# Layer 3's bias product of a dense FFN: one pass over 18 stacked rows of high and low parts, and a fill tile that moves to a later stage

## The chip, the cores and the metric

The kernel runs on one core of one Trainium2 chip. The metric is the device time of one execution, in microseconds, as the median of several runs.

## The reference, cut to what matters

`x` is 128 batches of 128 tokens with 128 features. The network has two layers, each a graph part followed by an FFN part with experts, all with a residual sum and layer norm around them. The change lies in the FFN of the first layer. It has six experts, the two best of each token count, and every expert is computed for every token:

```python
h1 = relu(einsum('bsd,edh->bseh', features, expert_w1) + expert_b1)
h2 = relu(einsum('bseh,ehf->bsef', h1, expert_w2) + expert_b2)
expert_out = einsum('bsef,efo->bseo', h2, expert_w3) + expert_b3
sel = take_along_axis(expert_out, top_i[:, :, :, None], axis=2)
combined = sum(sel * routing_weights[..., None], axis=2)
```

The weight of an expert for a token (zero for four of the six) is called its mask here. Since the mask is not negative, the kernel multiplies it into layer 2 before the relu, sums layer 3 over the experts in one PSUM bank, and adds the biases of layer 3 as one more product: `expert_b3` (6 rows of 128) times the masks (6 rows, one column for each token).

## The kernel before, in words

The program is a list of blocks. In a block each engine has its own instruction list, written by hand, with semaphores between them; all engines meet at a barrier where a block ends. The SyncE queue (SP) issues nearly all DMAs. Tensors are carved from SBUF stage by stage, and those of a stage are given back when it ends.

The blocks that the change touches, in order of time:

- The first block (line 291) loads the inputs. GpSimd (POOL) also fills a tile, `fill` (128 partitions of 4x132 values), with zeros and row numbers, at lines 308 to 313. The tile lives to the end of the program, since `fill` is not carved but taken once at line 144.
- The mask block (line 919) comes after the router (lines 837 to 914) and the choice of the two experts (line 771). TensorE turns the masks (line 925), ScalarE (ACT) copies four of the six from PSUM (line 931) and VectorE (DVE) two (line 937), and SP writes them to the DRAM scratch `mask_dram` in 4 DMAs (line 945). SP waits for them, and the block ends.
- The expert block (line 961) runs over 32 groups of 512 tokens. In a group TensorE takes six steps, one for each expert `e`: `layer2(e)`, `layer1(e + 3)` and `layer3(e - 2)`, where numbers beyond the group belong to the next or the last one. Each is a `product` of three matmuls (lines 253 to 255), which work on float32r operands: a value is split into a high and a low part, and low by high, high by low and high by high are summed. In step 1 the bias product of the group before (`biases3`, line 1042) follows, in step 3 the four turns back (`turn_back`, line 1048). `biases3` is one matmul in plain float32: weights `b3rows` (6 rows), moving operand `Y[0:6]` of the group, where SP has put the group's mask rows over data that are no longer needed (line 996). SP loads them at the start of a group, after `ys_low` of that group, and then the six masks, each broadcast to 128 partitions (line 1002) into one of three tiles, as soon as `mixed_ready` frees it.
- The splitting is done by the other engines: ACT has `relu1` (line 1084), `high1` (1091), `high2` (1097), `high_y` (1101) and `keep_out` (1106); POOL has `low_y` (1131) and `low1` (1137); DVE has `mix` (1165), `low2` (1171), `add` (1176) and the statistics (200).
- The graph block of the second layer (line 1212) loads the LSTM weights (line 1233), and SP issues 72 DMAs that write `fill` to `rows_dram` (line 1235). Nothing in this block waits for them.

The lines on which the working rests most:

```python
nc.tensor.matmul(psO[v][:, :], b3rows[0:E0, :], Y[0:E0, cols(g)], start=False, stop=True)   # L1045
...
def product(dst, w_high, w_low, x_high, x_low, start, stop):
    nc.tensor.matmul(dst, w_low, x_high, start=start, stop=False)                           # L253
    nc.tensor.matmul(dst, w_high, x_low, start=False, stop=False)                           # L254
    return nc.tensor.matmul(dst, w_high, x_high, start=False, stop=stop)                    # L255
```

Of the kernel before, what the change touches and what calls it, by code (L numbers as in the profile page):

```python
# [112 lines left out]
def build(nc, xT, small, edges, ids, ffn0, lstm, ffn1, out):  # L113
    ctx = ExitStack()
    with ctx:
# [27 lines left out]
        ids_sb = sb("ids_sb", [P, B + 2 * NQ], I32)  # L143
        fill = sb("fill", [P, NQ, ROW])
        NT = sb("NT", [P, 2, B])
# [38 lines left out]
        outs_dram = nc.dram_tensor("outs_scratch", (2 * TOKENS + SLOTS, D), F32, kind="Internal").ap()  # L184
        mask_dram = nc.dram_tensor("mask_scratch", (G, E0, NB, P), F32, kind="Internal").ap()
        s_mask = kept_sem("s_mask")
        s_out = kept_sem("s_out")
# [51 lines left out]
        def cols(g):  # L239
            return bass.ds(g * W, W)  # L240
# [50 lines left out]
        with nc.Block() as block:  # L291
            fill_ready = sem("fill_ready")
            parts = len(s_x)
# [4 lines left out]
            def _(sp):  # L298
# [7 lines left out]
            @block.gpsimd  # L306
            def _(pool):
                nc.gpsimd.memset(fill[:, :, :], 0.0).then_inc(fill_ready, 1)
                pool.wait_ge(fill_ready, 1)
                pool.wait_ge(s_ids, 16)  # L310
                nc.gpsimd.tensor_copy(fill[:, :, D:D + 2].rearrange("p q c -> p c q").bitcast(I32),
                                      ids_sb[:, B:B + 2 * NQ].rearrange("p (c q) -> p c q", c=2))\
                    .then_inc(fill_ready, 1)

# [508 lines left out]
        b12 = [[consts0[:, l * E0 + e:l * E0 + e + 1] for e in range(E0)] for l in range(2)]  # L823
        b3rows = consts0[:, 2 * E0:2 * E0 + D]
        take = carve()
        mask0 = take(B, E0)
        maskT = take(E0, P)
        logits0 = take(B, E0)
        prob0 = take(B, E0)
# [89 lines left out]
        with nc.Block() as block:  # L919
            mask_turned, mask_kept = sem("d_mask_turned"), sem("d_mask_kept")  # L920

            @block.tensor
            def _(pe):
                for e in range(E0):
                    last = nc.tensor.transpose(banks[e // 4][:, (e % 4) * P:(e % 4 + 1) * P], mask0[:, :, e], ident)
                last.then_inc(mask_turned, 1)

            @block.scalar
            def _(act):
                act.wait_ge(mask_turned, 1)  # L930
                nc.scalar.copy(maskT[:, 0:4, :], banks[0][:, :].rearrange("p (a b) -> p a b", b=P))\
                    .then_inc(mask_kept, 1)

            @block.vector
            def _(dve):
                dve.wait_ge(mask_turned, 1)
                nc.vector.tensor_copy(maskT[:, 4:E0, :],
                                      banks[1][:, 0:(E0 - 4) * P].rearrange("p (a b) -> p a b", b=P))\
                    .then_inc(mask_kept, 1)

            @block.sync
            def _(sp):
                sp.wait_ge(mask_kept, 2)
                for b in range(NB):
                    sp.dma_start(mask_dram[:, :, b, :], maskT[b:B:NB, :, :]).then_inc(s_mask, 16)
                sp.wait_ge(s_mask, 16 * NB)

# [6 lines left out]
        h2s = [[take(W, dt=F32R) for _ in range(2)] for _ in range(2)]  # L954
        oT = take(W)
        h1 = work[:, 0:RELU, :]
        mixed = work[:, RELU:RELU + MIXED, :]
# [3 lines left out]
        with nc.Block() as block:  # L961
# [12 lines left out]
            mask_loaded = [sem(f"e_mask_loaded{i}") for i in range(MASKS)]  # L974
            rows_loaded = [sem(f"e_rows_loaded{u}") for u in range(2)]
            o_done = steps("e_o_done", 2)
# [12 lines left out]
            @block.sync  # L989
            def _(sp):  # L990
                sp.wait_ge(w_low, 1)
                with sp.Fori(0, G // 2) as it:
                    for u in range(2):
                        g = it * 2 + u
                        sp.wait_ge(ys_low.sem, ys_low.done(g))
                        sp.dma_start(Y[0:E0, cols(g)].rearrange("e (o c) -> e o c", o=1),
                                     mask_dram.rearrange("g e q p -> e g (q p)")[:, bass.ds(g, 1), :])\
                            .then_inc(rows_loaded[u], 16)
                        for e in range(E0):
                            i = (u * E0 + e) % MASKS  # L1000
                            sp.wait_ge(mixed_ready.sem, mixed_ready.done(g * E0 + (e - MASKS)))
                            sp.dma_start(masks[:, i:i + 1, :],
                                         mask_dram.rearrange("g e q p -> g (e q p)")
                                         [bass.ds(g, 1), e * W:(e + 1) * W]
                                         .unsqueeze(0).broadcast_to([P, 1, W]))\
                                .then_inc(mask_loaded[i], 16)

            @block.tensor
            def _(pe):
# [31 lines left out]

                def biases3(t, g, v):
# [12 lines left out]
                def body(t):  # L1055
                    for e in range(E0):
                        if t.has(0):
                            layer2(*t.group(0), e)
                        d, ee = ahead(e, 3)
                        if t.has(d):  # L1060
                            layer1(*t.group(d), ee)
                        d, ee = ahead(e, -2)
                        if t.has(d):
                            layer3(*t.group(d), ee)
                        if e == 1 and t.has(-1):
                            biases3(t, *t.group(-1))
                        if e == 3 and t.has(-1):
                            turn_back(*t.group(-1))
# [139 lines left out]
        h1T = take(2, W)  # L1208
        v2 = take(2, W)


        with nc.Block() as block:
            w_high, w_low = sem("g_w_high"), sem("g_w_low")
            bias_done, bias_kept = sem("g_bias_done"), sem("g_bias_kept")
# [1232 lines left out]
```

## Time and profile before

| | |
|---|---|
| median of 3 runs | 2774.22 us (2773.47 to 2779.99) |
| the profiled execution | 2773.19 us, its span 2771.3 us |
| mean granted TensorE clock | 0.914 of full speed |
| PE busy, DVE busy, ACT busy | 83%, 76%, 62% of the span |
| first and last bias product of layer 3 | 523.4 and 955.5 us |
| stretch of the mask block | about 488 to 495 us |
| stretch of the expert block | about 495 to 959 us |
| stretch of the second graph block | about 965 to 1081 us |

The table is read as a map: the first rows give the time that a change is measured against, the last ones say in which of the stages the touched code runs. Shares of the whole span say little about one stage, so the stage has to be looked at by itself. A row of a timeline has the start and the length of one instruction (or of a run of equal ones, with their count), its engine, line and operation, and in brackets how long its engine had been idle and what ended that.

### The profile page before, as it was taken

The numbers are of one execution on the slowest core, as the hardware profiler recorded it, in microseconds if no ns is written. First come the engines' busy times: TensorE is split into PE (matmuls) and PEld (weight loads), VectorE is DVE, ScalarE is ACT, GpSimd is POOL, SyncE is SP. The second block draws the span as 40 slices with busy tenths as digits, with TensorE's granted clock in tenths as the row PEclk, the third lists the DMA queues.
The fourth block names the chain that finished last, engine by engine and source line by source line (L and its number), as shares of the span: only waits on it lengthen the run. The fifth ranks groups of instructions, "written<-read, shape, count | busy, mean of one in ns | idle before, by whom it ended". The sixth has DMA issues, their size and how long they took to land. (4 is left out here: it accounts for less than half of the span.)

```text
span 2771.3 us, 49358 instructions
## 1 busy us (share of the span) xinstructions
PE 2302.1 (83%) x11756; PEld 1840.5 (66%) x11756; DVE 2116.0 (76%) x4626; ACT 1713.6 (62%) x2956; POOL 897.8 (32%) x792
## 2 busy tenths in 40 slices
PE   3997987799999898789898985727777799999970
PEld 3995964577777697567887763315556577777750
DVE  7666965577777787877787889666666699999968
ACT  1552333688888645877787873413333488888865
POOL 0000000577777400000000003127777456666650
PEclk9997998899999999999999995858788899999985
DMA  3000000344434392000000001001111122222229
GB/s 141 0 0 1 0 19 0 94 114 113 113 113 112 101 224 67 0 0 0 0 0 1 0 1 55 14 15 52 50 52 51 47 76 82 78 83 78 79 63 364
DMA packets 135028, 169.93 MB, mean 61 GB/s; under 512 B 15872, under 2 KB 90624, under 8 KB 133696
## 3 DMA queue, kind: packets, MB, share of 16 engines
q1 hardware_dynamic: 112960, 124.73, 16.2%
q0 software_dynamic: 17408, 36.21, 3.9%
q10 hardware_dynamic: 4608, 8.39, 0.8%
q8 instruction: 22, 0.36, 0.1%
q14 instruction: 30, 0.25, 0.0%
HBM read 104.84 MB, written 64.42 MB: 61 GB/s over the span
## 5 line engine op out<-in xcount | busy, mean ns | idle before, releaser
L253 PE MATMUL bank<-t 128*128 128x512 f32 (+1 forms) x2232 | 911.9, 409 | 95.9 <-DVE t L1502 69.7
L255 PE MATMUL bank<-t 128*128 128x512 f32 (+1 forms) x2232 | 869.0, 389 | 0.0
L254 PE MATMUL bank<-t 128*128 128x512 f32 (+1 forms) x2232 | 868.9, 389 | 0.0
L253 PEld LDWEIGHTS bank<-t 128*128 128x128 f32 x2232 | 432.9, 194 | 238.8 <-issue 92.0
L255 PEld LDWEIGHTS bank<-t 128*128 128x128 f32 x2232 | 431.0, 193 | 85.2
L254 PEld LDWEIGHTS bank<-t 128*128 128x128 f32 x2232 | 433.6, 194 | 65.9
L2073 POOL DMA_INDIRECT outs_scratch<-t x288 | 293.1, 1018 | 214.8 <-DMA outs_scratch<-t 109.7
L1469 ACT ACTIVATE t<-bank,t 128x512 f32<-128x512 f32 (+1 forms) x504 | 295.1, 640 | 89.7 <-PE bank L255 67.2
L1838 POOL DMA_INDIRECT rows_scratch<-t x256 | 258.4, 1009 | 190.3 <-DVE t L1875 108.6
L1137 POOL TENSOR_TENSOR t<-t 128x512 fp32r<-128x512 f32 x192 | 260.9, 1365 | 132.7 <-ACT t L1091 132.7
L1670 POOL CAST t<-t 128x1024 fp32r<-128x1024 f32 x9 | 9.4, 1041 | 761.1 <-DMA t<-ffn_dram 760.8
L1165 DVE SCALAR_TENSOR_TENSOR t<-bank,t 128x512 f32<-128x512 f32 x192 | 143.1, 745 | 110.6 <-PE bank L255 107.6
L2193 ACT ACTIVATE t<-bank,t 128x512 f32<-128x512 f32 x288 | 197.4, 686 | 44.1 <-PE bank L255 43.4
L1131 POOL TENSOR_TENSOR t<-t 128x512 fp32r<-128x512 f32 x32 | 56.6, 1768 | 494.3 <-ACT t L1101 494.3
L2264 DVE TENSOR_TENSOR t<-t 128x512 fp32r<-128x512 f32 x288 | 202.3, 702 | 9.9
L1924 ACT ACTIVATE t<-bank,t 128x512 f32<-128x512 f32 x128 | 88.0, 687 | 195.2 <-PE bank L255 144.9
L234 DVE TENSOR_SCALAR t<-X,MEAN,RSTD 128x128 f32 (+1 forms) x512 | 166.8, 391 | 24.8 <-PE bank L247 12.6
L1171 DVE SCALAR_TENSOR_TENSOR t<-t 128x512 fp32r<-128x512 f32 x192 | 168.0, 875 | 5.3 <-ACT t L1097 1.4
L1084 ACT ACTIVATE t<-bank,t 128x512 f32<-128x512 f32 x192 | 131.7, 686 | 64.3 <-PE bank L255 58.4
L247 PE MATMUL bank<-small_sb,t 128*128 128x128 f32 x512 | 101.9, 334 | 74.9 <-DVE t L234 59.6
L247 PEld LDWEIGHTS bank<-small_sb,t 128*128 128x128 f32 x512 | 68.4, 167 | 95.7 <-issue 40.7
L2262 DVE CAST t<-t 128x512 fp32r<-128x512 f32 x288 | 125.8, 437 | 7.1 <-ACT t L2193 1.4
(253 smaller groups left out, 3946.6 us busy)
## 6 DMA issues: line engine op xcount, KB each, us to landing
t<-mask_scratch SPq DMA_DIRECT2D x192, 256.0 KB, 3.3
rows_scratch<-fill SPq DMA_DIRECT2D x72, 264.0 KB, 5.5
t<-rows_scratch SPq DMA_DIRECT2D x72, 264.0 KB, 2.9
t<-outs_scratch SPq DMA_DIRECT2D x32, 512.0 KB, 10.6
X<-xT_dram SPq DMA_DIRECT2D x8, 1024.0 KB, 14.1
out_dram<-X ACTq DMA_DIRECT2D x32, 256.0 KB, 8.1
t<-ffn_dram SPq DMA_DIRECT2D x9, 512.0 KB, 3.5
outs_scratch<-t POOLq DMA_INDIRECT x288, 2.2
```

Of the source, the lines that this page charges most:

```text
L234: ins = nc.vector.tensor_scalar(dst[:, b * D:(b + 1) * D], X3[:, bass.ds(g * NB + b, 1), :], MEAN[:, bass.ds(g * NB + b, 1)], RSTD[:, bass ...
L247: last = nc.tensor.transpose(banks_[v][:, b * P:(b + 1) * P], src[:, v, b * P:(b + 1) * P], ident)
L253: nc.tensor.matmul(dst, w_low, x_high, start=start, stop=False)
L254: nc.tensor.matmul(dst, w_high, x_low, start=False, stop=False)
L255: return nc.tensor.matmul(dst, w_high, x_high, start=False, stop=stop)
L1137: nc.gpsimd.tensor_tensor(h1s[e % 3][1], h1[:, e % 2, :], h1s[e % 3][0].bitcast(F32), ALU.subtract)\
L1171: nc.vector.scalar_tensor_tensor(h2s[e % 2][1], mixed[:, e % 2, :], 0.0, h2s[e % 2][0].bitcast(F32), ALU.max, ALU.subtract).then_inc(h2_lo ...
L1469: nc.scalar.activation(flat(gates[u][k]), flat(banks[4 * u + k]), ACT.Tanh if k == g_ else ACT.Sigmoid, bias=bias_g[:, (p - 1) * 4 + k:(p ...
L1838: nc.gpsimd.indirect_dma_start(rows_dram, bass.IndirectOffsetOnAxis(ap=at, axis=0), xa[v][:, b, :], None).then_inc(scattered[v], 16)
L2073: nc.gpsimd.indirect_dma_start(outs_dram, bass.IndirectOffsetOnAxis(ap=at, axis=0), yrow[u][:, j, :], None).then_inc(sent[u], 16)
L2193: nc.scalar.activation(gf[k % 2], psU[k][:, :], ACT.Gelu, bias=b1s[u][:, k:k + 1])\
L2264: nc.vector.tensor_tensor(gs[k][1], gf[k % 2], gs[k][0].bitcast(F32), ALU.subtract)\
```

## The change

1. The masks and the biases of layer 3 are split into high and low float32r parts, once, in the mask block. The biases are stacked as high, high, low in 18 partitions of `b3parts` (two small DMAs within SBUF), the masks as high, low, high in a second DRAM scratch, `parts_dram` (12 DMAs beside the 4 of before). The copies from PSUM are both on DVE now; ACT makes the high parts, DVE the low ones.
2. In the expert block SP no longer writes the 6 mask rows over `Y` at a group's start. It loads the 18 rows of the group into a tile of their own, `mask_rows`, between the broadcast loads of experts 4 and 5, after a wait for `o_done` of the group before. The bias product is one float32r matmul with 18 rows of contraction.
3. `fill` is carved in the second graph block, filled there by POOL, and SP waits for it before the 72 writes, and for the 72 writes before the block ends.

```diff
-        fill = sb("fill", [P, NQ, ROW])
...
+        parts_dram = nc.dram_tensor("mask_parts_scratch", (G, 3, E0, NB, P), F32, kind="Internal").ap()
...
+        b3parts = take(D, dt=F32R)
         take = carve()
         mask0 = take(B, E0)
         maskT = take(E0, P)
+        mask_parts = [take(E0, P, dt=F32R) for _ in range(2)]
+        b3low = take(D, dt=F32R)
...
             @block.scalar
             def _(act):
-                act.wait_ge(mask_turned, 1)
-                nc.scalar.copy(maskT[:, 0:4, :], banks[0][:, :].rearrange("p (a b) -> p a b", b=P))\
-                    .then_inc(mask_kept, 1)
+                act.wait_ge(s_ffn0, 32)
+                nc.scalar.copy(b3parts[0:E0, :], b3rows[0:E0, :]).then_inc(b3_high, 1)
+                act.wait_ge(mask_kept, 2)
+                nc.scalar.copy(mask_parts[0], maskT).then_inc(mask_high, 1)
 
             @block.vector
             def _(dve):
+                dve.wait_ge(b3_high, 1)
+                nc.vector.tensor_tensor(b3low[0:E0, :], b3rows[0:E0, :], b3parts[0:E0, :].bitcast(F32), ALU.subtract)\
+                    .then_inc(b3_low, 1)
                 dve.wait_ge(mask_turned, 1)
-                nc.vector.tensor_copy(maskT[:, 4:E0, :],
-                                      banks[1][:, 0:(E0 - 4) * P].rearrange("p (a b) -> p a b", b=P))\
-                    .then_inc(mask_kept, 1)
+                for i in range(2):
+                    part, bank = turned(i)
+                    nc.vector.tensor_copy(maskT[:, part, :], bank).then_inc(mask_kept, 1)
+                dve.wait_ge(mask_high, 1)
+                nc.vector.tensor_tensor(mask_parts[1], maskT, mask_parts[0].bitcast(F32), ALU.subtract)\
+                    .then_inc(mask_low, 1)
 
             @block.sync
             def _(sp):
+                sp.wait_ge(b3_high, 1)
+                sp.dma_start(b3parts[E0:2 * E0, :].bitcast(F32), b3parts[0:E0, :].bitcast(F32)).then_inc(s_mask, 16)
+                sp.wait_ge(b3_low, 1)
+                sp.dma_start(b3parts[2 * E0:3 * E0, :].bitcast(F32), b3low[0:E0, :].bitcast(F32)).then_inc(s_mask, 16)
                 sp.wait_ge(mask_kept, 2)
                 for b in range(NB):
                     sp.dma_start(mask_dram[:, :, b, :], maskT[b:B:NB, :, :]).then_inc(s_mask, 16)
-                sp.wait_ge(s_mask, 16 * NB)
+                sp.wait_ge(mask_high, 1)
+                for b in range(NB):
+                    for l in (0, 2):
+                        sp.dma_start(parts_dram[:, l, :, b, :], mask_parts[0][b:B:NB, :, :].bitcast(F32))\
+                            .then_inc(s_mask, 16)
+                sp.wait_ge(mask_low, 1)
+                for b in range(NB):
+                    sp.dma_start(parts_dram[:, 1, :, b, :], mask_parts[1][b:B:NB, :, :].bitcast(F32))\
+                        .then_inc(s_mask, 16)
+                sp.wait_ge(s_mask, 16 * (2 + 4 * NB))
...
-                        sp.wait_ge(ys_low.sem, ys_low.done(g))
-                        sp.dma_start(Y[0:E0, cols(g)].rearrange("e (o c) -> e o c", o=1),
-                                     mask_dram.rearrange("g e q p -> e g (q p)")[:, bass.ds(g, 1), :])\
-                            .then_inc(rows_loaded[u], 16)
...
+                            if e == 4:
+                                sp.wait_ge(o_done.sem, o_done.done(g - 1))
+                                sp.dma_start(mask_rows[0:3 * E0, :].rearrange("e (o c) -> e o c", o=1).bitcast(F32),
+                                             parts_dram.rearrange("g l e q p -> (l e) g (q p)")[:, bass.ds(g, 1), :])\
+                                    .then_inc(rows_loaded, 16)
...
-                    pe.wait_ge(rows_loaded[v], t.it * 16 + 16 if t.u else t.it * 16)
-                    nc.tensor.matmul(psO[v][:, :], b3rows[0:E0, :], Y[0:E0, cols(g)], start=False, stop=True)\
+                    pe.wait_ge(rows_loaded, g * 16 + 16)
+                    nc.tensor.matmul(psO[v][:, :], b3parts[0:3 * E0, :], mask_rows[0:3 * E0, :], start=False, stop=True)\
                         .then_inc(o_done.sem, 1)
...
                 sp.dma_start(lstm_sb, lstm).then_inc(s_lstm, 16)
+                sp.wait_ge(fill_ready, 2)
                 with sp.Fori(0, BLOCKS) as j:
                     sp.dma_start(rows_dram.rearrange("(n q p) c -> p n q c", p=P, q=NQ)[:, bass.ds(j, 1)],
-                                 fill[:, :, :]).then_inc(s_fill, 16)
+                                 fill).then_inc(s_fill, 16)
+                sp.wait_ge(s_fill, 16 * BLOCKS)
```

How the built program's order moves. TensorE's list in the loop of the expert block, at the bias product (`bank` is a PSUM bank, `t` any carved tile; REGISTER_ALU works out a wait's value, ISA is a wait of its own), before:

```order
L253 MATMUL bank<-t 128x512 [waits e_h2_low]
L254 MATMUL bank<-t 128x512
L255 MATMUL bank<-t 128x512
L1044 REGISTER_ALU
L1045 ISA [waits e_rows_loaded1]
L1045 MATMUL bank<-t 128x512
L1027 REGISTER_ALU
L253 MATMUL bank<-t 128x512 [waits e_mixed_ready,e_h1_low]
```

and now:

```order
L253 MATMUL bank<-t 128x512 [waits e_h2_low]
L254 MATMUL bank<-t 128x512
L255 MATMUL bank<-t 128x512
L1065 ISA
L1066 MATMUL bank<-t 128x512 [waits e_rows_loaded]
L1048 REGISTER_ALU
L253 MATMUL bank<-t 128x512 [waits e_mixed_ready,e_h1_low]
```

The product stays at its place, between layer 3 of step 1 and layer 2 of step 2; the wait sits on the matmul now, and no address of the matmul depends on the group any more. SP's list in the mask block and at the first steps of the expert loop, before:

```order
L945 DMA mask_scratch<-t 192x1x128 [waits d_mask_kept]
L945 DMA mask_scratch<-t 192x1x128 x3
L919 UNCONDITIONAL_BRANCH [waits s_mask]
L989 UNCONDITIONAL_BRANCH [waits barrier_Pool_Activation_PE_DVE_SP_release]
L992 UNCONDITIONAL_BRANCH [waits e_w_low]
L992 ISA
L996 ISA [waits e_ys_low]
L996 DMA t<-mask_scratch 6x512
```

and now:

```order
L950 DMA t<-t 6x128 [waits d_b3_high]
L952 DMA t<-t 6x128 [waits d_b3_low]
L955 DMA mask_scratch<-t 192x1x128 [waits d_mask_kept]
L955 DMA mask_scratch<-t 192x1x128 x3
L959 DMA mask_parts_scratch<-t 32x6x128 [waits d_mask_high]
L959 DMA mask_parts_scratch<-t 32x6x128 x7
L963 DMA mask_parts_scratch<-t 32x6x128 [waits d_mask_low]
L963 DMA mask_parts_scratch<-t 32x6x128 x3
L912 UNCONDITIONAL_BRANCH [waits s_mask]
```

The twelve writes stand behind the four of before and ahead of the block's end. SP's list in the loop now, around the load of the 18 rows:

```order
L1018 DMA t<-mask_scratch 128x512
L1024 REGISTER_ALU
L1025 ISA [waits e_o_done]
L1025 DMA t<-mask_parts_scratch 18x512
L1017 REGISTER_ALU
L1018 ISA [waits e_mixed_ready]
L1018 DMA t<-mask_scratch 128x512
```

The load of the rows has moved from the head of a group to a place between the broadcast loads of experts 4 and 5, with a new wait ahead of it.

## Rows read from the trace of the kernel before

**Rows 1.** Windows of the expert loop: busy us by engine, granted clock, DMA share, GB/s
```profile
530.00:810.00 280.00, 280.00 (x1202) 214.95 (x1201) 211.31 (x341) 235.20 (x401) 197.60 (x141) 1.00 0.41 113
```
**Rows 2.** Waits, 520 to 940 us: who waited for whom, us, times, longest
```profile
DVE t L1165 <- PE bank L255: 96.7, 107, 1.7
ACT t L1084 <- PE bank L255: 52.9, 60, 1.4
PEld bank L253 <- issue: 22.8, 30, 0.8
...
ACT t L1084 <- POOL t L1137: 2.7, 2, 1.4
```
**Rows 3.** Timeline of PE and PEld around one bias product
```profile
705.03 0.39 PE L255 MATMUL bank<-t 128*128 128x512 f32 x1
705.88 0.59 PE L1045 MATMUL bank<-t 6*128 x1
706.40 0.50 PE L253 MATMUL bank<-t 128*128 128x512 f32 x1
706.74 0.40 PE L254 MATMUL bank<-t 128*128 128x512 f32 x1
...
705.35 0.29 PEld L1045 LDWEIGHTS bank<-t 6*128 6x128 f32 x2 [0.35 <-issue]
706.40 0.19 PEld L253 LDWEIGHTS bank<-t 128*128 128x128 f32 x1 [0.76 <-issue]
```
**Rows 4.** Source view of line 1045: durations min/median/max
```profile
L1045 PE MATMUL bank<-t x64: 587/640/692, 523.4 to 955.5; 6*128 x56, 6*128 6x512 f32 x8
```
**Rows 5.** Timeline of PE and PEld at the turns back, same group
```profile
710.38 0.40 PE L255 MATMUL bank<-t 128*128 128x512 f32 x1
710.39 0.59 PEld L1052 LDWEIGHTS bank<-small_sb,t 128*128 128x128 f32 x4
```
**Rows 6.** Timeline of PEld in the router: line 910 with 64 rows, then 247 with 128
```profile
442.15 0.41 PEld L910 LDWEIGHTS bank<-small_sb,t 64*128 64x128 f32 x3
442.58 0.20 PEld L247 LDWEIGHTS bank<-small_sb,t 128*128 128x128 f32 x2
```
**Rows 7.** Timeline of ACT, DVE and POOL behind the same bias product
```profile
708.09 0.69 ACT L1084 ACTIVATE t<-bank,t 128x512 f32<-128x512 f32 x1 [1.36 <-PE bank L255]
707.40 0.75 DVE L1165 SCALAR_TENSOR_TENSOR t<-bank,t 128x512 f32<-128x512 f32 x1 [1.68 <-PE bank L255]
709.51 1.29 POOL L1137 TENSOR_TENSOR t<-t 128x512 fp32r<-128x512 f32 x1 [1.41 <-ACT t L1091]
```
**Rows 8.** Timeline: the mask block, and the expert block to its first matmul
```profile
489.79 0.59 ACT L931 COPY t<-bank 128x512 f32<-128x512 f32 x1 [6.65 <-PE bank L925]
489.79 0.42 DVE L937 COPY t<-bank 128x256 f32<-128x256 f32 x1 [2.11 <-PE bank L925]
490.40 2.60 SPq L945 DMA_DIRECT2D mask_scratch<-t  x4
495.32 2.11 ACT L1077 CAST t<-t 128x2304 fp32r<-128x2304 f32 x1 [4.94 <-PEq L919]
502.32 0.80 PE L253 MATMUL bank<-t 128*128 128x512 f32 x1 [12.58 <-POOL t L1131]
```
**Rows 9.** Source views of lines 945, 1002 and 1235: ns of one DMA issue min/median/max
```profile
L945 SPq DMA_DIRECT2D mask_scratch<-t x4: 592/605/653, 490.4 to 492.4; - x4
L1002 SPq DMA_DIRECT2D t<-mask_scratch x192: 332/333/365, 503.1 to 946.2; - x192
L1235 SPq DMA_DIRECT2D rows_scratch<-fill x72: 384/767/2879, 965.5 to 1057.8; - x72
```
**Rows 10.** Windows in the mask block, one microsecond
```profile
493.00:494.00 1.00, 0.00 (x0) 0.00 (x0) 0.00 (x0) 0.00 (x0) 0.00 (x0) 0.50 0.61 186
```
**Rows 11.** Timeline of the first block: POOL fills the tile
```profile
0.74 0.54 POOL L308 MEMSET fill<- 128x528 f32 x1 [0.29 <-POOLq L2441]
```
**Rows 12.** SP's waits, 940 to 1110 us
```profile
SPq L1212 <- PEq L1212: 21.6, 1, 21.6
```

More of the change, by code:

```diff
@@ L291, in build @@
         with nc.Block() as block:
-            fill_ready = sem("fill_ready")
             parts = len(s_x)
@@ L304, in _ @@
                     sp.dma_start(X[:, i * n:(i + 1) * n], xT[:, i * n:(i + 1) * n]).then_inc(s_x[i], 16)
[L306 to L313, printed above, removed]
             @block.vector
@@ L920, in build @@
             mask_turned, mask_kept = sem("d_mask_turned"), sem("d_mask_kept")
+            mask_high, mask_low = sem("d_mask_high"), sem("d_mask_low")
+            b3_high, b3_low = sem("d_b3_high"), sem("d_b3_low")
             @block.tensor
@@ L926, in _, with turned @@
                 last.then_inc(mask_turned, 1)
+            def turned(i):
+                first, end = i * 4, min(E0, i * 4 + 4)
+                return slice(first, end), banks[i][:, 0:(end - first) * P].rearrange("p (a b) -> p a b", b=P)
             @block.scalar
             def _(act):
-                act.wait_ge(mask_turned, 1)
-                nc.scalar.copy(maskT[:, 0:4, :], banks[0][:, :].rearrange("p (a b) -> p a b", b=P))\
-                    .then_inc(mask_kept, 1)
+                act.wait_ge(s_ffn0, 32)
+                nc.scalar.copy(b3parts[0:E0, :], b3rows[0:E0, :]).then_inc(b3_high, 1)
+                act.wait_ge(mask_kept, 2)
+                nc.scalar.copy(mask_parts[0], maskT).then_inc(mask_high, 1)
             @block.vector
             def _(dve):
+                dve.wait_ge(b3_high, 1)
+                nc.vector.tensor_tensor(b3low[0:E0, :], b3rows[0:E0, :], b3parts[0:E0, :].bitcast(F32), ALU.subtract)\
+                    .then_inc(b3_low, 1)
                 dve.wait_ge(mask_turned, 1)
-                nc.vector.tensor_copy(maskT[:, 4:E0, :],
-                                      banks[1][:, 0:(E0 - 4) * P].rearrange("p (a b) -> p a b", b=P))\
-                    .then_inc(mask_kept, 1)
+                for i in range(2):
[4 more added lines that the diff above has]
+                    .then_inc(mask_low, 1)
             @block.sync
             def _(sp):
+                sp.wait_ge(b3_high, 1)
+                sp.dma_start(b3parts[E0:2 * E0, :].bitcast(F32), b3parts[0:E0, :].bitcast(F32)).then_inc(s_mask, 16)
+                sp.wait_ge(b3_low, 1)
+                sp.dma_start(b3parts[2 * E0:3 * E0, :].bitcast(F32), b3low[0:E0, :].bitcast(F32)).then_inc(s_mask, 16)
                 sp.wait_ge(mask_kept, 2)
@@ L955, in build @@
         oT = take(W)
+        mask_rows = take(W, dt=F32R)
         h1 = work[:, 0:RELU, :]
@@ L974, in build @@
             mask_loaded = [sem(f"e_mask_loaded{i}") for i in range(MASKS)]
-            rows_loaded = [sem(f"e_rows_loaded{u}") for u in range(2)]
+            rows_loaded = sem("e_rows_loaded")
             o_done = steps("e_o_done", 2)
@@ L1040, in layer3, with biases3 @@
                         .then_inc(l3_done.sem, 1)
-                def biases3(t, g, v):
-                    pe.wait_ge(rows_loaded[v], t.it * 16 + 16 if t.u else t.it * 16)
-                    nc.tensor.matmul(psO[v][:, :], b3rows[0:E0, :], Y[0:E0, cols(g)], start=False, stop=True)\
+                def biases3(g, v):
+                    pe.wait_ge(rows_loaded, g * 16 + 16)
+                    nc.tensor.matmul(psO[v][:, :], b3parts[0:3 * E0, :], mask_rows[0:3 * E0, :], start=False, stop=True)\
                         .then_inc(o_done.sem, 1)
@@ L1065, in body @@
                         if e == 1 and t.has(-1):
-                            biases3(t, *t.group(-1))
+                            biases3(*t.group(-1))
                         if e == 3 and t.has(-1):
@@ L1209, in build @@
         v2 = take(2, W)
+        fill = take(NQ, ROW)
         with nc.Block() as block:
+            fill_ready = sem("g_fill_ready")
             w_high, w_low = sem("g_w_high"), sem("g_w_low")
@@ L1233, in _ @@
                 sp.dma_start(lstm_sb, lstm).then_inc(s_lstm, 16)
+                sp.wait_ge(fill_ready, 2)
                 with sp.Fori(0, BLOCKS) as j:
                     sp.dma_start(rows_dram.rearrange("(n q p) c -> p n q c", p=P, q=NQ)[:, bass.ds(j, 1)],
-                                 fill[:, :, :]).then_inc(s_fill, 16)
+                                 fill).then_inc(s_fill, 16)
+                sp.wait_ge(s_fill, 16 * BLOCKS)
+            @block.gpsimd
+            def _(pool):
+                nc.gpsimd.memset(fill, 0.0).then_inc(fill_ready, 1)
+                pool.wait_ge(fill_ready, 1)
+                pool.wait_ge(s_ids, 16)
+                nc.gpsimd.tensor_copy(fill[:, :, D:D + 2].rearrange("p q c -> p c q").bitcast(I32),
+                                      ids_sb[:, B:B + 2 * NQ].rearrange("p (c q) -> p c q", c=2))\
+                    .then_inc(fill_ready, 1)
             @block.vector
```

## The prediction
> **What bounds the kernel now.** The touched code runs in one stage, so I read that stage first. The windows view of the expert loop [rows 1] has TensorE's matmuls busy for all of 280 us at a granted clock of 1.00 (its level of 2.4 GHz), while ACT is busy for 235.2, DVE for 211.3 and POOL for 197.6. The view of waits over the loop [rows 2] says the same from the other side: DVE waited 96.7 us for TensorE and ACT 52.9; ACT waited for POOL only twice, and TensorE for no other engine. Its only gaps are "issue", 22.8 us at the matmul behind the bias product. So in this loop, and in it alone, TensorE's time is the kernel's time, for as long as the others keep up.
>
> The timeline around one bias product [rows 3] gives its price. The matmuls of a product start 0.227 us apart. The last one ahead of the bias starts at 705.03, the second one behind it at 706.74: 1.71 us for what would be two ordinary steps, 0.454 us. The bias product costs 1.256 us. Its median record is 640 ns against 390 of an ordinary one [rows 3, 4]; two records (x64 for 32 groups) make one product. Taking off the 0.16 us by which an ordinary record (0.39) outlasts its step (0.227), the second record of 0.59 streams for 0.43 us, and two stream for 0.86. The remaining 0.40 us stands at the two edges: the first weight load starts at 705.35, 0.32 us behind the matmul at 705.03, where ordinary loads start together with it, and the load behind the bias starts at 706.40, when its streaming is over (705.88 + 0.43 = 706.31), instead of during it. Each edge is about 0.20 us.
>
> **Term 1, the bias product.** Two records of 0.43 us become one float32r pass of 512 columns, which I price as an ordinary one, 0.227 us: fewer rows of contraction do not lengthen it (6 rows did not shorten it). That takes 0.63 us from each group. What becomes of the edges is not shown by any row, so I bound it. The edges could come from the narrow tile (6*128 between 128*128), which the change keeps (18 rows), or from what it removes: the plain float32 operands, the wait as an instruction of its own, the address that depends on the group. Float32 operands alone are not the cause: the turns back are plain float32 too, and their first weight load starts at 710.39, with the matmul at 710.38 [rows 5]. Their tile is 128*128. In the router the tile goes from 64 to 128 rows. The three loads of line 910 from 442.15 take 0.41 us, one of them 0.19, so they start 0.11 us apart, the last at 442.37; the load of line 247 starts 0.21 us behind it, at 442.58 [rows 6]. The edge behind the bias also precedes a matmul that the change leaves as it was. The nearest rows therefore say: the edges belong to the tile's shape and stay. New cost 0.227 + 0.40 = 0.63 us, gain 0.63 us a group, times 32: **20.1 us**. With the edges gone it is 1.256 - 0.227 = 1.03 us a group, 33.0 us.
>
> The Trainium skill ("TensorE: Matmul & The Clock Gate", Step-by-step: what each phase is for) says that TensorE pulls a weight load ahead of a running matmul when the row groups don't conflict or the load goes to the background buffer. By that rule nothing need stop the load at a change of rows, the edges would be due to the wait or the address, and the sum would take 33.0 us in place of 20.1. The trace disagrees behind the bias product, where the load at 706.40 was not pulled ahead.
>
> **Who keeps up.** A group is 13.9 us long (432.1 us from the first bias product to the last, 31 groups on [rows 4]) and would be 13.3. Behind the bias product DVE has been idle for 1.68 us, ACT for 1.36 and POOL for 1.41 [rows 7], so all have worked off what was queued, and 0.63 us less leaves over 0.7 us to each. ACT, the busiest, goes from 235.2 in 280 us (84%) to 88%. I price this at nothing; if the cover were gone, TensorE would wait for `h2_low` at layer 3.
>
> **Term 2, the mask block.** It lies on the path of all engines: TensorE has nothing between 490 and 502.32 us [rows 8].
> - The copies: ACT's 0.59 us and DVE's 0.42 ran side by side; now DVE does both, about 0.65 + 0.42, so that the first write is issued some 0.5 us later.
> - SP's queue: four writes are issued at 490.4 to 492.4, every 0.667 us [rows 9]; an issue takes 0.605 us, and the queue adds the rest. Twelve more of the same size stand behind them: 8.0 us. Ahead of them the two small DMAs of `b3parts` issue while TensorE still turns the masks. ACT's high parts (about 0.9 us for 768 columns) and DVE's low parts are ready before SP comes to them, 2.7 and 8 us after the masks are kept.
> - The end: the last write lands, and the barrier opens 2.9 us behind the last issue (492.4 to 495.32) [rows 8, 9], as before.
>
> Together **+8.5 us**. Bounds for an issue: 0.33 us, as the loads of line 1002 take, gives 12 x 0.33 + 0.5 = +4.5; 1.30 us, the pace of the 72 writes of line 1235 (92.3 us for 71 steps) [rows 9], gives +16.1. I take 0.667 since the shape is that of line 945 and the DMA engines were no more than 0.61 busy at its height [rows 10].
>
> **Terms at nothing.**
> - The rows' load in the loop. SP loses its wait for `ys_low` and one DMA at a group's head and gets them back at step 4 of its loads. It reaches that point when the mix of expert 1 is done; the bias product of the group before follows on TensorE within about 1.5 us, while the next broadcast load waits for the mix of expert 2, a sixth of a group, 2.3 us, later. So nothing queues behind the new wait. The load is wanted a whole group, some 13 us, later. If that cover were gone, the bias product would wait, then everything on TensorE.
> - `fill` in the graph block. Filling takes 0.54 us [rows 11] and a small copy, at the block's start, and SP's 72 writes begin about 1 us later. SP then waits for them; it had issued the last of them by 1058 us [rows 9] and then waited 21.6 us for the block's end [rows 12]. Less the later start, a write has some 20 us to land. If that cover were gone, the block would end later by what is missing.
> - POOL's fill in the first block goes; TensorE and DVE do not wait for it.
>
> **The sum.** 2773.19 - 20.1 + 8.5 = 2761.6 us against the profiled execution, which lies 1.0 us below the median shown. I forecast **2762 us**, 0.4% less.
>
> **The rivals.**
> - *The edges go with the float32 address and wait.* For it: the edge ahead of the bias product has three register or wait steps in TensorE's queue. Against it: rows 5 and 6, and the edge behind. 2773.2 - 33.0 + 8.5 = **2749 us**. This is also what the page's rule gives.
> - *The change doesn't do what it says*: the stacked product is still issued as two records, now of 0.227 us. Gain 0.40 a group, 12.8: **2769 us**. Or a shorter step makes DVE or ACT late for half of the gain, 10 us: **2772 us**. Against the second: the idle time in rows 7.
> - *The writes clog* (slower than before). The mask block's sixteen writes each carry 192 pieces. If SP had to wait for room at each of the twelve, as at the longest issue of line 1235 (2.88 us) [rows 9], the block would grow by 12 x 2.88 + 0.5 = 35.1 us: **2788 us**. It decides from 1.63 us an issue, where the gain of 20.1 is eaten; slower by 0.3% needs 2.3 us. Against it: four such writes in a row took 0.59 to 0.65 us each.
>
> **How the numbers follow.** About 0.3%, 8.3 us, is what a measurement of this kernel can tell from no change, so faster means below 2765.9. Forecast (2757 to 2766 with the bounds of term 2 at its likelier values): 0.70. Edges gone: 0.12. Two records or a lost half: 0.13. Clogging or a wait that I haven't seen: 0.05. The range takes in the second case and, above, the slow bound of term 2 with the full gain (2769): **2747 to 2769**. Within the forecast case some 0.05 falls above 2765.9. Faster 0.77, same 0.18, slower 0.05.
>
> **What would show it.** In the profile of the changed kernel line 1066 should have 32 matmuls (18*128) of about 0.39 us, with 1.08 us from the start of the matmul ahead to that of the second one behind (0.68 if the edges go), and a group 13.3 us long. The expert block's first cast should come 12.9 us after SP's first write to `mask_scratch`, where it came 4.9 us after it before [rows 8]. SP should still be waiting at the end of the graph block. I am wrong if TensorE shows waits for DVE or ACT in the loop, if the sixteen issues are not 0.67 us apart, or if the second graph block is longer than before.

## The result, and the profile after

The changed kernel's median is 2759.82 us (2757.9 to 2761.26, 4 runs) against 2774.13 us; the ratio is 0.9942 with a 95% interval of 0.9928 to 0.9957. That is 16 us less by the ratio and 14 by the medians, where 12 were forecast. Two more sets of runs, each on another chip, gave 0.9954 (0.9927 to 0.9981) and 0.9945 (0.9932 to 0.9959). The profiled execution took 2757.9 us, its span is 2756.1.

The timeline of TensorE's matmuls and weight loads around one bias product of the changed kernel, to be laid beside [rows 3]:

```profile
719.25 0.39 PE L255 MATMUL bank<-t 128*128 128x512 f32 x1
719.56 0.50 PE L1066 MATMUL bank<-t 18*128 18x512 f32 x1
719.99 0.50 PE L253 MATMUL bank<-t 128*128 128x512 f32 x1
720.33 0.39 PE L254 MATMUL bank<-t 128*128 128x512 f32 x1
```

```profile
719.56 0.18 PEld L1066 LDWEIGHTS bank<-t 18*128 18x128 f32 x1 [0.35 <-issue]
719.99 0.19 PEld L253 LDWEIGHTS bank<-t 128*128 128x128 f32 x1 [0.24 <-issue]
```

There is one record where there were two. From the matmul ahead (719.25) to the second one behind (720.33) it is 1.08 us, the number of the prediction, and so it is in the median of the 32 groups. From the first bias product to the last (532.2 to 944.7) a group takes 13.3 us. Both weight loads still start late: both edges are there. The record lasts 0.50 us and not the 0.39 that the prediction named as a sign: it starts together with its late load (both at 719.56), so it holds a part of the edge.

The mask block and the head of the expert block in the timeline of the changed kernel, which answer to [rows 8]:

```profile
491.82 2.60 SPq L955 DMA_DIRECT2D mask_scratch<-t  x4
491.83 0.83 ACT L932 CAST t<-t 128x768 fp32r<-128x768 f32 x1 [2.36 <-DVE t L942]
492.69 0.96 DVE L944 TENSOR_TENSOR t<-t 128x768 fp32r<-128x768 f32 x1 [0.90 <-ACT t L932]
494.47 5.18 SPq L959 DMA_DIRECT2D mask_parts_scratch<-t  x8
499.69 2.56 SPq L963 DMA_DIRECT2D mask_parts_scratch<-t  x4
504.52 2.11 ACT L1098 CAST t<-t 128x2304 fp32r<-128x2304 f32 x1 [11.86 <-PEq L912]
511.52 0.79 PE L253 MATMUL bank<-t 128*128 128x512 f32 x1 [20.79 <-POOL t L1152]
```

The sixteen writes follow one another without a hole, at some 0.65 us each, where the prediction had 0.667. The high and low parts are ready (492.66 and 493.65) before SP comes to their writes at 494.47 and 499.69. From the first write to the expert block's first cast it is 12.70 us, against 4.92 before.

The view of waits, 530 to 940 us, and the windows of the expert loop, which answer to [rows 1, 2]:

```profile
DVE t L1186 <- PE bank L255: 64.9, 120, 1.1
ACT t L1105 <- PE bank L255: 38.0, 65, 0.8
PEld bank L1066 <- issue: 10.9, 31, 0.4
PEld bank L253 <- issue: 7.6, 31, 0.2
```

```profile
530.00:810.00 280.00, 280.00 (x1237) 222.41 (x1236) 232.19 (x354) 246.03 (x419) 206.73 (x148) 1.00 0.44 120
```

TensorE is still the bound of the loop. DVE and ACT still wait for it, only less: between 530 and 940 us they waited 94.3 and 51.5 us in the kernel before, and 64.9 and 38.0 now. ACT is busy for 246.0 of the 280 us, the 88% of the prediction. TensorE's matmuls wait for DVE and ACT at the end of the loop alone (from 940 us on), 1.5 and 0.7 us over the whole expert block, against 1.3 and 0.7 before. SP's waits, 930 to 1110 us, show the graph block (as [rows 12]) with its new waits, and those from 495 to 955 us the wait for the bias product:

```profile
SPq L1234 <- PEq L1234: 14.8, 1, 14.8
...
SPq L1234 <- DMA rows_scratch<-t: 5.0, 1, 5.0
...
SPq L1258 <- POOL t L1268: 0.6, 1, 0.6
...
SPq L1025 <- PE bank L1066: 10.4, 31, 0.4
```

SP waited 0.6 us for the fill and 5.0 for its writes, and then 14.8 for the others at the block's end. From that block's first cast to the first cast of the next one it is 116.9 us before and 116.7 now. For the bias product SP waited in nearly every group, but never more than 0.4 us, and the next broadcast load, at 721.90 in the group shown above, came 1.4 us behind the issue of the rows, after a wait for DVE's mix. A ledger by stage, from the first starts in both timelines (mask block's first write 490.40 and 491.82, expert block's first matmul 502.32 and 511.52, the graph block's first cast, of line 1289 before and 1323 now, 965.12 and 954.14, the end of the spans):

| stretch | before, us | now, us | difference | forecast |
|---|---|---|---|---|
| start of the span to the first write of the masks | 490.40 | 491.82 | +1.4 | +0.5 |
| first write of the masks to the first matmul | 11.92 | 19.70 | +7.8 | +8.0 |
| first matmul to the graph block's first cast | 462.80 | 442.62 | -20.2 | -20.1 |
| the cast to the end of the span | 1806.2 | 1802.0 | -4.2 | 0 |

The differences add up to the 15.2 us between the two spans. Of the 1.4 us in the first row 1.0 stands ahead of the masks' turns on TensorE, which started at 488.21 and 489.20; the profile of the mask block alone (below), with the same stages ahead, has 488.27, so that part is spread. The later stages, whose code is the same but for the graph block's fill, account for 4 us that my sum has no term for.

### The profile page after: what moved, and what is told of

Read it like the earlier page. It is cut to its first block and busy times, and to the rows that moved or that the text cites. A ratio compares the mean times of both kernels' runs of the same rounds, so it can differ in the third digit from the quotient of the medians.

```text
span 2756.1 us, 49317 instructions
## 1 busy us (share of the span) xinstructions
PE 2276.0 (83%) x11724; PEld 1832.5 (66%) x11724; DVE 2135.8 (77%) x4629; ACT 1715.1 (62%) x2957; POOL 900.2 (33%) x792
## 5 line engine op out<-in xcount | busy, mean ns | idle before, releaser
L1192 DVE SCALAR_TENSOR_TENSOR t<-t 128x512 fp32r<-128x512 f32 x192 | 183.8, 957 | 5.5 <-ACT t L1118 1.6
## 6 DMA issues: line engine op xcount, KB each, us to landing
t<-outs_scratch SPq DMA_DIRECT2D x32, 512.0 KB, 10.4
```

Source lines behind the costliest of these rows:

```text
L1192: nc.vector.scalar_tensor_tensor(h2s[e % 2][1], mixed[:, e % 2, :], 0.0, h2s[e % 2][0].bitcast(F32), ALU.max, ALU.subtract).then_inc(h2_lo ...
```

## The experiments

**Where the edges come from.** The cheapest way to ask is to keep everything and change the tile's shape: zero rows up to 128, written once by POOL into `b3parts` and `mask_rows`.

```diff
-nc.tensor.matmul(psO[v][:, :], b3parts[0:3 * E0, :], mask_rows[0:3 * E0, :], start=False, stop=True)
+nc.tensor.matmul(psO[v][:, :], b3parts[0:P, :], mask_rows[0:P, :], start=False, stop=True)
...
+                nc.gpsimd.memset(b3parts.bitcast(F32), 0.0).then_inc(b3_zero, 1)
...
+                nc.gpsimd.memset(mask_rows.bitcast(F32), 0.0).then_inc(rows_zero, 1)
```

> The changed kernel with the stacked bias and mask rows padded with zero rows from 18 to 128 rows of contraction; the zero rows are written once, nothing else moves. The time from the start of the matmul ahead of the bias product to the start of the second one behind it is 1.08 us in the changed kernel. Theory A (each edge of 0.20 us comes from a tile of fewer rows between tiles of 128): 0.68 us, so 0.40 us less a group, 12.8 us less in all, about 2747 us. Rival B (the edges come from the wait ahead of the bias product, or from an operand that is not used otherwise): 1.08 us stays, about 2760 us.

Measured: 2747.63 us by the median, ratio 0.9907 (0.9890 to 0.9923). TensorE's timeline of this run, and its weight loads:

```profile
699.71 0.39 PE L255 MATMUL bank<-t 128*128 128x512 f32 x1
699.94 0.39 PE L1074 MATMUL bank<-t 128*128 128x512 f32 x1
700.17 0.39 PE L253 MATMUL bank<-t 128*128 128x512 f32 x1
700.39 0.39 PE L254 MATMUL bank<-t 128*128 128x512 f32 x1
```

```profile
699.72 0.19 PEld L1074 LDWEIGHTS bank<-t 128*128 128x128 f32 x1
699.94 0.19 PEld L253 LDWEIGHTS bank<-t 128*128 128x128 f32 x1
```

The step is 0.68 us (699.71 to 700.39), and each load starts with the matmul ahead of it. The wait, the operands and the DMA are those of the changed kernel, so rival B falls: seven times the rows cost less time. The same with 64 rows:

> The same with zero rows up to 64 rows of contraction. Theory A: a tile of 64 rows is still another shape than 128, so both edges stay, 1.08 us a group and about 2760 us. If only tiles of 32 rows and fewer had edges, it would be 0.68 us and about 2747 us. Rival B: 1.08 us as well.

```profile
705.14 0.39 PE L255 MATMUL bank<-t 128*128 128x512 f32 x1
705.46 0.50 PE L1074 MATMUL bank<-t 64*128 64x512 f32 x1
705.89 0.50 PE L253 MATMUL bank<-t 128*128 128x512 f32 x1
706.22 0.39 PE L254 MATMUL bank<-t 128*128 128x512 f32 x1
```

1.08 us, and one execution of 2758.15 us: 64 rows keep both edges. As far as these runs go they are no matter of few rows, but of fewer rows than the neighbours have. A stream of small tiles of one size was not run.

**What the operands cost by themselves.** The bias product of 18 rows in plain float32:

```diff
-b3parts[0:3 * E0, :], mask_rows[0:3 * E0, :], start=False
+b3parts[0:3 * E0, :].bitcast(F32), mask_rows[0:3 * E0, :].bitcast(F32), start=False
```

> The changed kernel with the bias product of 18 rows in plain float32 instead of float32r; address and wait stay as changed. My working: the streaming is 0.86 us again in place of 0.227 and the edges keep their 0.40 us: 1.71 us as in the kernel before, 20.3 us more than the changed kernel in all, about 2780 us. If a part of the edges of before came from the address that depends on the group or from the wait of its own, it is less than 1.71 us.

```profile
713.16 0.39 PE L255 MATMUL bank<-t 128*128 128x512 f32 x1
713.48 1.12 PE L1066 MATMUL bank<-t 18*128 18x512 f32 x2
714.53 0.50 PE L253 MATMUL bank<-t 128*128 128x512 f32 x1
714.87 0.40 PE L254 MATMUL bank<-t 128*128 128x512 f32 x1
```

The step is 1.71 us, that of the kernel before, though the address no longer depends on the group and the wait is on the matmul. One execution took 2779.94 us, 20.1 more than the changed kernel's first median, which is from another set of runs. On its own chip it stands beside 2779.67 us, the median of the next experiment, which has the rows, the address and the wait of before. So the change's whole gain in the loop is the operands' kind, 0.63 us a group, and the address and the wait give nothing that can be seen.

**The mask block alone.** The changed kernel with the bias product and the row loads of before; the mask block and the fill stay changed.

```diff
-                    nc.tensor.matmul(psO[v][:, :], b3parts[0:3 * E0, :], mask_rows[0:3 * E0, :], start=False, stop=True)\
+                    nc.tensor.matmul(psO[v][:, :], b3rows[0:E0, :], Y[0:E0, cols(g)], start=False, stop=True)\
```

> The changed kernel with the bias product and its row loads of before (plain float32, 6 rows, rows loaded over Y at a group's start), but with the mask block as changed and the fill tile where the change puts it. It shows term 2 alone: the mask block's first write to the expert block's first cast 12.7 us instead of 4.9, and about 8.3 us more than the kernel before, 2782 us (ratio 1.003). If the change gained anything outside of the bias product (the two profiles differ by 3 us more in the late stages than at the end of the expert block), it is less, about 2779 us.

Measured: 2779.67 us by the median of 10, ratio 1.0024 (1.0015 to 1.0034), which is 4 to 9 us more; the medians differ by 7.2 us. Its profile has 12.69 us from the first write to the first cast:

```profile
490.90 2.60 SPq L955 DMA_DIRECT2D mask_scratch<-t  x4
```

```profile
503.59 2.11 ACT L1097 CAST t<-t 128x2304 fp32r<-128x2304 f32 x1 [11.85 <-PEq L912]
```

The price is real. The medians put it 1.3 us under my 8.5, but the interval holds 8.5 as well. Whether there is a difference, in the spread between executions or in a small gain of later stages, can't be told from it.

**The fill alone,** in the kernel before (carved and filled in the second graph block, with both waits of SP):

> The kernel before with the third part of the change alone: the fill tile is carved and filled in the second graph block, and SP waits for its writes there. I priced it at nothing: ratio 1.000, the block as long as before. If moving it gains or costs something in later stages, it shows here as up to 3 us (ratio 0.999).

Measured: ratio 1.0007 (0.9978 to 1.0036). No gain or cost is seen, but the interval is wide: on this chip the executions of the kernel before itself lay between 2771 and 2788 us, and only ratios of runs taken side by side mean anything there. SP's waits, 900 to 1110 us, show 25.3 us to spare at the block's end:

```profile
SPq L1202 <- PEq L1202: 25.3, 1, 25.3
...
SPq L1202 <- DMA rows_scratch<-t: 5.0, 1, 5.0
```

The changed kernel ran beside it:

> The changed kernel once more, beside the runs below. By my working it is 11.6 us faster than the kernel before; its first runs gave about 15 by the medians. If the 3 us above my sum belong to the change, the ratio stays near 0.994; if they are the spread between single executions, it comes nearer to 0.996.

Its ratio was 0.9954 (0.9927 to 0.9981), and the two possibilities that I had set side by side are both inside.

**What bounds the mask block.** ACT issues the eight writes of the high parts in its own queue, SP the other eight.

```diff
+                act.wait_ge(mask_high, 1)
+                for b in range(NB):
+                    for l in (0, 2):
+                        act.dma_start(parts_dram[:, l, :, b, :], mask_parts[0][b:B:NB, :, :].bitcast(F32))\
+                            .then_inc(s_mask, 16)
```

> The changed kernel with the eight writes of the high mask parts issued by ACT in its own queue, beside SP's eight (four masks, four low parts). Theory A (the mask block is bound by the issues in one queue, 0.65 us each): the last issue starts at about 6.4 us behind SP's first write instead of 9.8, and the expert block's first cast comes 8.4 us behind it instead of 12.7: 4.3 us less than the changed kernel. Rival B (the block is bound by the data that the 16 DMA engines move): the cast stays near 12.7 us, no gain.

```profile
491.38 2.61 SPq L960 DMA_DIRECT2D mask_scratch<-t  x4
494.04 2.62 SPq L963 DMA_DIRECT2D mask_parts_scratch<-t  x4
```

```profile
492.25 5.45 ACTq L936 DMA_DIRECT2D mask_parts_scratch<-t  x8
499.98 2.11 ACT L1098 CAST t<-t 128x2304 fp32r<-128x2304 f32 x1 [7.76 <-PEq L912]
```

The cast came 8.60 us behind the first write (491.38 to 499.98), 4.1 less than in the changed kernel. Eight issues take ACT 5.45 us beside SP's, nearly as long as the 5.18 in one queue. So the issues are the bound, not the data. The cast follows the end of the last issue by 2.3 us wherever it is looked at: before (493.00 to 495.32), now (502.25 to 504.52) and here (497.70 to 499.98). By the ratio, 0.9938 (0.9907 to 0.9970), the 4 us can't be seen in the whole: the interval holds 0.9942 and 0.9927 alike.

**A version that beats both.** 128 rows of contraction; the high mask parts written once, by ACT, and loaded twice in the loop:

```diff
+                for b in range(NB):
+                    act.dma_start(parts_dram[:, 0, :, b, :], mask_parts[0][b:B:NB, :, :].bitcast(F32))\
+                        .then_inc(s_mask, 16)
...
-                                sp.dma_start(mask_rows[0:3 * E0, :].rearrange("e (o c) -> e o c", o=1).bitcast(F32),
-                                             parts_dram.rearrange("g l e q p -> (l e) g (q p)")[:, bass.ds(g, 1), :])\
-                                    .then_inc(rows_loaded, 16)
+                                rows = parts_dram.rearrange("g l e q p -> (l e) g (q p)")
+                                sp.dma_start(mask_rows[0:2 * E0, :].rearrange("e (o c) -> e o c", o=1).bitcast(F32),
+                                             rows[:, bass.ds(g, 1), :]).then_inc(rows_loaded, 16)
+                                sp.dma_start(mask_rows[2 * E0:3 * E0, :].rearrange("e (o c) -> e o c", o=1).bitcast(F32),
+                                             rows[0:E0, bass.ds(g, 1), :]).then_inc(rows_loaded, 16)
...
-                    nc.tensor.matmul(psO[v][:, :], b3parts[0:3 * E0, :], mask_rows[0:3 * E0, :], start=False, stop=True)\
+                    nc.tensor.matmul(psO[v][:, :], b3parts[0:P, :], mask_rows[0:P, :], start=False, stop=True)\
```

> A version that is meant to beat both. The changed kernel with 128 rows of contraction (zero rows from 18 on), the high mask parts written once (four writes, in ACT's queue) and loaded twice in the loop, the four masks and four low parts in SP's. Theory A: the bias product costs 0.227 us a group (12.8 us less than the changed kernel), and the mask block ends with SP's eighth issue: the expert block's first cast 7.5 us behind the first write instead of 12.7 (5.2 us less). Together 18 us less than the changed kernel, about 2742 us, ratio about 0.988 to the kernel before. Rival: the second load of rows in the loop delays the broadcast load of expert 5 and gives a part back.

> The leaner version once more, since its first runs had a spread of 14 us that the kernel before had on that chip as well. Ratio 0.988, that is 0.0065 below the changed kernel's.

Measured: 0.9884 (0.9856 to 0.9913), and again 0.9882 (0.9866 to 0.9897). The second time its median was 2745.97 us beside 2779.39 of the kernel before and 2763.6 of the changed one. The timeline of that second run:

```profile
490.69 2.61 SPq L965 DMA_DIRECT2D mask_scratch<-t  x4
493.35 2.60 SPq L968 DMA_DIRECT2D mask_parts_scratch<-t  x4
```

```profile
498.21 2.11 ACT L1107 CAST t<-t 128x2304 fp32r<-128x2304 f32 x1 [6.68 <-PEq L912]
```

The cast comes 7.52 us behind the first write. By the medians the whole is 17.6 us faster than the changed kernel on the same chip, where 18 were expected; the second row load costs nothing that can be seen.

**The gain without the change.** If the edges belong to the tile's shape alone, the kernel before can lose them too. Rows 6 to 127 of `b3rows` are zeros as loaded, and `Y` holds finite numbers there, so one line does it:

```diff
-nc.tensor.matmul(psO[v][:, :], b3rows[0:E0, :], Y[0:E0, cols(g)], start=False, stop=True)
+nc.tensor.matmul(psO[v][:, :], b3rows, Y[:, cols(g)], start=False, stop=True)
```

> The kernel before with one line edited: the bias product contracts all 128 rows of b3rows (rows 6 to 127 are zeros already) with all 128 rows of Y. Plain float32, address and wait of before, mask block of before. Theory A (the edges are the tile's shape, whatever the operands, the wait and the address are): from the matmul ahead to the second one behind 0.454 + 0.86 = 1.31 us instead of 1.71, so 0.40 us less a group, 12.8 us less in all, ratio 0.9954, about what the change itself gains. Rival B (plain float32 with an address of the group keeps an edge of its own): 1.71 us or something between, ratio above 0.997.

> The changed kernel a third time, beside the one-line version on the same chip. By the two runs so far (0.9942 and 0.9954) and by my working (0.9958) the ratio is 0.994 to 0.996, and within 0.001 of the one-line version's.

```profile
701.96 0.39 PE L255 MATMUL bank<-t 128*128 128x512 f32 x1
702.19 1.02 PE L1045 MATMUL bank<-t 128*128 x2
702.64 0.80 PE L253 MATMUL bank<-t 128*128 128x512 f32 x1
703.28 0.40 PE L254 MATMUL bank<-t 128*128 128x512 f32 x1
```

```profile
701.97 0.41 PEld L1045 LDWEIGHTS bank<-t 128*128 128x128 f32 x2
702.62 0.19 PEld L253 LDWEIGHTS bank<-t 128*128 128x128 f32 x1 [0.24 <-issue]
```

The step is 1.32 us (701.96 to 703.28), as theory A has it, and rival B falls. The first load starts with the matmul ahead, and the load behind starts while the bias product still streams, 0.4 us ahead of its end (703.21, less the 0.16 by which a record outlasts its streaming). The one-line version's ratio is 0.9951 (0.9937 to 0.9964) and the changed kernel's, beside it, 0.9945 (0.9932 to 0.9959): one line and no mask block gains what the change gains, as far as this can be measured.

## Why the prediction was right

- **Term 1** (20.1 us) came out at 20.2 in the ledger, and twice more by itself: plain operands in the changed kernel cost 20.1 us in one execution, and the changed kernel's first median lies 19.8 below that of the mask block alone, from another set of runs. From first cast to first cast the expert block takes 469.8 us before and 449.6 in each of the three profiles of the changed kernel. Its working held: one record, streaming of an ordinary pass, 1.08 us in the timeline. Only the record's own length, 0.50 us where 0.39 stood, was missed, and no term rests on it.
- **The edges stay** was the choice that decided between 2762 and 2749 us. It rested on the turns back (plain float32, 128 rows, no edge) and on the router's change of rows [rows 5, 6]. The runs with 128 and 64 rows and the one-line version show it directly. The Trainium skill ("TensorE: Matmul & The Clock Gate", Step-by-step: what each phase is for) allows the early weight load when row groups don't conflict or when it goes to the background buffer. The prediction read it as saying that nothing need stop the load at a change of rows. In the traces something does: at 6, 18 and 64 rows beside 128 no load was pulled ahead, in either direction. The page does not say which loads go to the background buffer, so the traces refute that reading of mine and not its words.
- **Term 2** was forecast at +8.5. The profile has +7.8 from the first write on. The write's own delay can be read from the six turns on TensorE ahead of it, which started at 488.21 before and 489.20 now: 2.19 us to the first write before, 2.62 now, 0.4 of my 0.5. Together +8.2; as a whole it measured 4 to 9 us. The issue time in the queue was the right row to take it from, not the bounds of 0.33 and 1.30 us.
- **The terms at nothing** held: SP's wait for the bias product took at most 0.4 us at a time (10.4 in all) and made nothing late, the fill's writes had landed 14.8 us before the block's end. TensorE waited for no new engine in the loop.
- **What the sum missed** is size, not sign: the medians say 14 us where 12 stood, the ratio 16. The profiles have 4.2 us less behind the expert block, in stages whose code was not touched but for the fill, and the traces say where.
  - 2.3 us lie between the first copy of line 1685 (1719 now) and the memset of line 1863 (1897): 138.6 us before, 136.2 now. But in the two later profiles of the changed kernel it is 138.3, and in the one-line version, whose code there is that of before, 136.0. So this part is spread.
  - 1.6 us lie between the first copy of line 2168 (2202 now) and the end: 574.6 us before and in the one-line version, 573.0, 573.3 and 573.3 in the three profiles of the changed kernel, 574.3 with the fill alone; the variants of the changed kernel have 573.0 to 573.5, but for 576.5 with two queues. This part, 1.3 to 1.6 us, comes back nearly each time and seems to belong to the change. What in the change causes it was not tried.
  - The stretch between these two (from line 1863 to line 2168 of before) is where whole executions differ most: 350.5 us in both first profiles, 353.7 and 354.2 in the later ones of the changed kernel, 363.5 with two queues, and 364.3 and 354.5 in the two profiles of the leaner version. So most of what sets profiled executions of one kernel apart, the 2760.7 us span of the repeated profile among them (4.6 more than the first, without any edit), sits in stages that the change leaves alone.

  The fill's ratio of 1.0007 does not speak for a gain, and the intervals of the three sets hold 0.9958, my sum, in two cases and miss it by 0.0001 in the first. That the forecast of 2762 us lies 2 us from the first median is in part luck: the later medians of the same kernel were 2771.0 and 2763.6 us. The two terms of the sum are another matter; they were met in the stages themselves (-20.2 and +8.2).

## What to carry to other kernels

In a stream of full matmuls, price a small one by the starts of its neighbours, not by its own record: here the record of one ordinary pass hid two edges that cost nearly twice as much as its streaming. Before splitting operands into high and low parts to save passes, pad the contraction to the neighbours' tile: zeros in the weights are enough, the other operand need only be finite. Work put into a one-time block between two barriers counts in full there. Here its price was the number of DMA issues in one queue: count them, share them between queues, and write nothing twice that can be read twice.

## What the runs showed of the hardware that I had not expected

- A matmul of 64 rows between matmuls of 128 costs as much as one of 18: 0.63 us against 0.23 for 128 rows, all with 512 columns at a granted clock of 1.00.
- VectorE's low part got slower as the loop got shorter, though the instruction is the same. The groups of instructions in the window 530 to 930 us, one row each from the kernel before, the changed one and the leaner version's second run (count, then busy us and mean ns of one; the one-line version has 922 ns):

```profile
L1171 DVE SCALAR_TENSOR_TENSOR t<-t 128x512 fp32r<-128x512 f32 x172 | 149.6, 870 | 3.8
```

```profile
L1192 DVE SCALAR_TENSOR_TENSOR t<-t 128x512 fp32r<-128x512 f32 x180 | 173.2, 962 | 4.4 <-ACT t L1118 0.5
```

```profile
L1202 DVE SCALAR_TENSOR_TENSOR t<-t 128x512 fp32r<-128x512 f32 x184 | 190.3, 1034 | 0.7 <-ACT t L1127 0.3
```

  Where it gets slow can be read from the same traces. Its length goes with how long GpSimd's `low1`, if it is running already, still has to run. In the kernel before, a low part of VectorE that starts 0.06 us ahead of the end of `low1` lasts 0.68 us; in the leaner version one that starts 1.12 us ahead of it lasts 1.68:

```profile
692.84 1.28 POOL L1137 TENSOR_TENSOR t<-t 128x512 fp32r<-128x512 f32 x1
694.06 0.68 DVE L1171 SCALAR_TENSOR_TENSOR t<-t 128x512 fp32r<-128x512 f32 x1
```

```profile
670.10 1.29 POOL L1168 TENSOR_TENSOR t<-t 128x512 fp32r<-128x512 f32 x1
670.27 1.68 DVE L1202 SCALAR_TENSOR_TENSOR t<-t 128x512 fp32r<-128x512 f32 x1
```

  Over the 141 to 151 low parts of each window that start beside a running `low1`, the length is 0.6 us plus 0.85 to 0.96 of the time that `low1` has left (a straight line through them, correlation above 0.99 in all four kernels). This time grows from 0.31 us in the mean before to 0.44 now and 0.53 in the leaner version. No run moved one engine's work to test whether the one causes the other. TensorE's matmuls waited for this instruction only at the end of the loop, 1.3 us before and 1.5 now. But it eats the cover that my sum counted on: between 530 and 930 us DVE's wait for TensorE fell from 91.3 to 63.4 us.
- The two DMAs of six rows within SBUF took SP 0.89 and 0.68 us to issue, more than one of the 96 KB writes at 0.65. The second ended at 491.13, before the masks were kept at 491.80, so they cost nothing here; on the path they would cost 1.6 us, an estimate from their sum.
